# Reading the weight plan once for four tiles, in the expert tiles of a four-layer mixer with mixture-of-experts layers

## The chip, the cores and the metric

The kernel runs on one core of one Trainium2 chip. The metric is the device time of one execution in microseconds, the median of several. Three runs of the kernel before gave 3668.06, 3673.23 and 3680.43 us. One further execution was recorded by the hardware profiler; it took 3665.83 us and its trace spans 3664.3 us. All rows below come from that execution.

## The reference, cut to what matters

The input x has 4 sequences of 512 tokens with 512 channels, so 2048 tokens. Four layers are added to it one after the other, each a recurrent mix of two inputs followed by a feed-forward part:

```
x = x + L0_ffn(cond(x, f))     # 16 routed experts, top 4, and one shared, weights packed in 4 bits
x = x + L1_ffn(cond(x, f))     # 64 experts, top 8, gate and up 512 -> 192, down 192 -> 512, bf16 in this kernel
x = x + L2_ffn(cond(x, f))     # dense, quantized
x = x + L3_ffn(cond(x, f))     # 64 experts, top 8, at most 64 tokens each
expert(t) = (silu(t @ gate) * (t @ up)) @ down
```

The tokens that chose an expert have to be multiplied by that expert's three weight matrices. Which tokens these are, and so how many tiles an expert gets, is known only once the router has run on the chip.

## The kernel before

**The stages.** The program runs stage after stage, each closed by a barrier of all engines: the unpacking of layer 0's weights, the first mix, then for layers 0 and 1 a routing stage (`route_stage`), a sending stage that writes the token rows to memory sorted by expert, and a stage of expert tiles (`tiles_stage`). A long chain stage does layer 2 with what lies around it, and a last stage of expert tiles does layer 3.

**The tiles.** `tiles_stage` takes the sorted rows 128 at a time (64 in layer 3). A tile belongs to one expert. Layer 0 has 97 tiles of 17 experts in fp32, layer 1 has 192 tiles of 64 experts in bf16, layer 3 has 64 tiles of 64 experts in fp32. For a tile t, PE (TensorE) turns the rows (`turn_x`, L1440), multiplies them with gate and up weights together (`gate_up`, L1452), turns the product of the middle (`turn_mid`, L1461) and multiplies with the down weights (`down`, L1470). Between these stand, for bf16, ACT (ScalarE) with four copies and an exponential (L1494, L1502, L1504, L1512), DVE (VectorE) with an addition, a reciprocal and the copy of the result (L1541, L1544, L1558), and POOL (GpSimd) with two products and the issue of the result's write (L1388, L1391, L1420).

**The order.** Each engine runs a loop of steps, `ring_steps`. Step t of PE does: read the plan, turn_x(t+1), gate_up(t), turn_mid(t-2), down(t-3). Step t of SP (SyncE) issues transfers only: the rows of tile t+1 (L1352), the gate-and-up weights of tile t (L1364), the down weights of tile t-2 (L1374). Buffers for rows and weights form rings of four (`RING`). SP may issue the gate-and-up weights of tile t when `gate_up(t-3)` is done, and the down weights of tile d when `down(d-3)` is done. Four steps are one turn of a hardware loop (L1289).

**The plan.** In layers 0 and 1 a tile's expert is not known when the program is built. The routing stage writes a small table, the plan, into partition 0 of SBUF: one row of four int32 for each tile, with the expert, the home (which of four weight buffers holds that expert's weights: the count of experts so far, modulo 4), the home of tile t-3, and a flag "fresh" for the first tile of an expert. `Planned.read` (L411) loads one row, four values, into registers of the engine that asks. SP reads a row twice in a step, ahead of L1364 (tile t) and ahead of L1374 (tile t-2); PE reads one row in a step, ahead of turn_x. SP's weight transfers are conditional: where "fresh" is 0 the instruction is issued and moves nothing, and its semaphore is still raised. Layer 3 knows its experts beforehand and reads no plan.

**Beside it.** In layer 0 the tiles stage carries other work between its steps (the recurrent ratios of the later layers, on DVE, POOL and ACT). In layer 1 there is nothing beside the tiles.

Of the kernel before, what the change touches and what calls it, by code (L numbers as in the profile page):

```python
# [19 lines left out]
class Stage:  # L20
# [360 lines left out]
class Route:  # L381
# [2 lines left out]

    def __init__(self, routed, total, top, tile, capacity=None, seq_major=False):
        self.routed, self.total, self.top, self.tile, self.capacity, self.seq_major = routed, total, top, tile, capacity, seq_major
        self.picks = top + total - routed
        self.tiles = total if capacity else TOKENS * self.picks // tile + total  # L390
        self.slots = self.tiles * tile
        self.rows = self.slots + (tile if capacity else 0)
        self.row = DIM + 1 + routed if capacity else DIM
# [3 lines left out]

RING = 4
LAG = 3
EXPERT, HOME, OLD_HOME, FRESH = range(4)  # L400


class Planned:


    def __init__(self, nc, plan, total):
        self.nc, self.plan, self.total = nc, plan, total

    def read(self, eng, n):
        row = self.plan[0:1, bass.ds(n, 1), :].rearrange("a n f -> a (n f)")  # L410
        return self.nc.values_load_multi_w_load_instructions(  # L411
            row, engines=[eng.engine], min_val=0, max_val=self.total - 1,
            skip_runtime_bounds_check_because="the routing stage writes every field of the row within its bound")[1]

    def within(self, value, top):
        return self.nc.s_assert_within(value, 0, top, skip_runtime_bounds_check_because="the routing stage keeps it within")

    def load_of(self, eng, n):
        fields = self.read(eng, n)
        return self.within(fields[EXPERT], self.total - 1), self.within(fields[HOME], RING - 1), self.within(fields[FRESH], 1)  # L420

    def homes(self, eng, n):
        fields = self.read(eng, n)
        return self.within(fields[HOME], RING - 1), self.within(fields[OLD_HOME], RING - 1)


STEPS = P // BATCH
# [10 lines left out]
def route_stage(nc, name, r, hT, ident, ones, before, gw_dram, expert_dram, slot_of, weight_of, plan,  # L438
# [11 lines left out]
    with Stage(nc, name) as s:  # L450
# [94 lines left out]
        def _(dve):  # L545
# [42 lines left out]
            def then(ins):  # L588
                nonlocal done
                done += 1  # L590
                ins.then_inc(finish, 1)
                dve.wait_ge(finish, done)
# [34 lines left out]
                then(dve.tensor_reduce(weight_of[:, tiles, :], hot[:, :, :, :], AX.X, ALU.add))  # L627

            n_t = r.tiles
            column = lambda c: plan[:, 0:n_t, c]  # L630
            then(dve.memset(plan[:, :, :], 0))
# [4 lines left out]
            then(dve.tensor_tensor_scan(order[:, :], fresh[:, :], zero_n[:, :], -1.0, ALU.add, ALU.add))  # L636
            dve.tensor_copy(column(FRESH), fresh[:, :])
            then(dve.tensor_copy(order_i[:, :], order[:, :]))
            dve.tensor_scalar(column(HOME), order_i[:, :], RING - 1, None, ALU.bitwise_and)
            then(dve.tensor_scalar(plan[:, LAG:n_t + LAG, OLD_HOME], order_i[:, :], RING - 1, None, ALU.bitwise_and))  # L640


def send_turns(eng, tile_work, side, side_turn, turns=None):
# [652 lines left out]
def tiles_stage(nc, name, r, dtype, inner, ident, x_rows, y_rows, gu_dram, d_dram, planned=None,  # L1296
# [13 lines left out]
    joined = 2 * inner <= SEQ  # L1310
    with Stage(nc, name) as s:
        ring = lambda n, shape, d=dtype, count=RING: [s.sb(f"{n}{j}", shape, d) for j in range(count)]
        wgu, wd = s.sb("wgu", [P, RING, CT, 2 * inner], dtype), s.sb("wd", [IP, RING, IC, DIM], dtype)
# [28 lines left out]
        @block.sync  # L1342
        def _(sp):
            if side:
                side.begin_sync(sp)

            def rows(t):

                if sums is not None:
                    after(sp, facts_kept, 2 * (t.n - RING + 1))  # L1350
                s.apart(sp, x_turned, t.n - RING + 1)
                sp.dma_start(xg[t.j][:, :], x_rows[bass.ds(t.n * T, T), :]).then_inc(xg_in[t.j], 16)  # L1352

            rows(Tile(0, 0))

            def step(t, turn, k):
                ahead = t.back(-1)
                if ahead.exists(n_t):
                    rows(ahead)
                if t.exists(n_t):  # L1360
                    if planned:
                        e, at, fresh = planned.load_of(sp, t.n)
                        after(sp, gu_done, t.n - RING + 1)
                        sp.dma_start(whole(wgu, at), gu_dram[bass.ds(e, 1), :, :].rearrange("e p n -> (e p) n"), cond=fresh)\  # L1364
                          .then_inc(gu_in[t.j], 16)
                    else:
                        after(sp, gu_done, t.n - RING + 1)
                        sp.dma_start(whole(wgu, t.j), gu_dram[bass.ds(t.n, 1), :, :].rearrange("e p n -> (e p) n")).then_inc(gu_in[t.j], 16)
                d = t.back(2)
                if d.exists(n_t):  # L1370
                    if planned:
                        e, at, fresh = planned.load_of(sp, d.n)
                        after(sp, y_done, d.n - RING + 1)
                        sp.dma_start(whole(wd, at), d_dram[bass.ds(e, 1), :, :].rearrange("e p n -> (e p) n"), cond=fresh)\  # L1374
                          .then_inc(down_in[d.j], 16)
                    else:
                        after(sp, y_done, d.n - RING + 1)
                        sp.dma_start(whole(wd, d.j), d_dram[bass.ds(d.n, 1), :, :].rearrange("e p n -> (e p) n")).then_inc(down_in[d.j], 16)
# [55 lines left out]
        def _(pe):  # L1434
# [8 lines left out]
            def gate_up(t, at):  # L1443
                b = t.j % 2
                pe.wait_ge(x_kept, t.n + 1)
                pe.wait_ge(gu_in[t.j], 16 * (t.q + 1))

                after(pe, gu_kept if low else mid_done, t.n - 1)
                halves = ((ps_g, 0, 2 * inner),) if joined else ((ps_g, 0, inner), (ps_u, inner, 2 * inner))
                for ps, lo, hi in halves:  # L1450
                    for kt in range(CT):
                        last = pe.matmul(ps[b][:, 0:hi - lo], xgT[t.j][:, kt, :], home(wgu, at, kt)[:, lo:hi],  # L1452
                                         start=kt == 0, stop=kt == CT - 1)
                last.then_inc(gu_done, 1)
# [8 lines left out]

            def down(t, at):
                pe.wait_ge(m_kept, t.n + 1)
                pe.wait_ge(down_in[t.j], 16 * (t.q + 1))

                after(pe, y_kept, t.n - 1)
                for c in range(IC):
                    last = pe.matmul(ps_y[t.j % 2][:, :], midT[t.j][:, c, :], home(wd, at, c), start=c == 0, stop=c == IC - 1)  # L1470
                last.then_inc(y_done, 1)

            turn_x(Tile(0, 0))

            def step(t, turn, k):
                ahead, m, d = t.back(-1), t.back(2), t.back(LAG)
                at, d_at = planned.homes(pe, t.n) if planned else (t.j, d.j)
                if ahead.exists(n_t):
                    turn_x(ahead)
                if t.exists(n_t):  # L1480
                    gate_up(t, at)
                if m.exists(n_t):
                    turn_mid(m)
                if d.exists(n_t):
                    down(d, d_at)
# [396 lines left out]
def program(nc, x, f, cond, mix_w, mix_u, l0_router, l0_gate_up, l0_gate_up_scales, l0_down, l0_down_scales,  # L1882
# [2 lines left out]
    def scratch(name, shape, dtype=FP32):  # L1885
        return nc.dram_tensor(name, shape, dtype, kind="Internal").ap()

    r0, r1, r3 = Route(16, 17, 4, P), Route(64, 64, 8, P, seq_major=True), Route(64, 64, 8, 64, capacity=64, seq_major=True)
    l0_gu, l0_dn = scratch("l0_gate_up", [17, P, CT * 768]), scratch("l0_down", [17, P, 3 * DIM])
    l1_gu, l1_dn = scratch("l1_gate_up_bf", l1_gate_up.shape, BF16), scratch("l1_down_bf", l1_down.shape, BF16)  # L1890
    row_scale, out_scale = scratch("f8_row_scale", [2 * F8_INNER]), scratch("f8_out_scale", [DIM])
# [2 lines left out]
    with Stage(nc, "all") as a:  # L1894
# [25 lines left out]
        def sparse(s, layer, r, dtype, inner, router, gate_up, down, slot_of, weight_of, beside=None, beside_send=None):  # L1920

            ident_in = ident_bf if dtype == BF16 else ident
            x_rows, y_rows = (rows_of(layer, n, r, dtype) for n in ("x", "y"))

            step = P * ZEROS * 4 // (DIM * mybir.dt.size(dtype))
            fills = [x_rows[lo:min(lo + step, r.rows), :] for lo in range(0, r.rows, step)]
            plan = s.sb("plan", [1, r.tiles + LAG, 4], INT32)
            route_stage(nc, f"route{layer}", r, hT, ident, ones, before, router, expert_of_tile, slot_of, weight_of, plan, fills)
            send_stage(nc, f"send{layer}", r, dtype, hT, ident, slot_of, x_rows, beside_send)
            tiles_stage(nc, f"tiles{layer}", r, dtype, inner, ident_in, x_rows, y_rows, gate_up, down, Planned(nc, plan, r.total), beside)  # L1930
            return y_rows

        def places_of(s, r):
# [112 lines left out]
```

## Time and profile before

| what | value |
|---|---|
| median of three runs | 3673.23 us |
| the profiled execution | 3665.83 us, span 3664.3 us |
| expert tiles of layer 0 | about 782 to 1597 us of the span |
| expert tiles of layer 1 | about 2106 to 2640 us |
| expert tiles of layer 3 | about 3285 to 3660 us |
| busy over the span | PE 54%, PE weight load 29%, DVE 65%, ACT 29%, POOL 49% |

The busy shares are means over stages with different limits, so each stage has to be read by itself. Transfers, register loads and other work of an engine's sequencer do not count as busy. SP has no busy share at all: what it does shows only in the rows of its instructions and in its waits.

### The profile page before, as it was taken

What the parts mean: (1) busy time and instruction counts of PE and PEld (TensorE: products, weight loads), DVE (VectorE), ACT (ScalarE), POOL (GpSimd) and SP (SyncE); (2) the same over time, 40 slices, a digit from 0 to 9 for tenths busy, and PEclk for the clock granted to TensorE, in tenths of its full rate; (3) what the DMA queues carried; (4) which work ended last, traced back from release to release, by engine and by line L of the source; (5) the groups of instructions that cost most, each with busy time, mean ns of one, the idle gap of its engine ahead of it and who ended that gap; (6) DMA issues with size and microseconds to landing.
All of it is one profiled execution on the core that took longest, in us unless ns stands there. A gap on an engine that the chain in (4) does not pass through costs nothing. (4 is left out here: it accounts for less than half of the span.)

```text
span 3664.3 us, 45318 instructions
## 1 busy us (share of the span) xinstructions
PE 1972.2 (54%) x8343; PEld 1059.3 (29%) x8360; DVE 2367.4 (65%) x3312; ACT 1063.4 (29%) x1935; POOL 1797.4 (49%) x1938
## 2 busy tenths in 40 slices
PE   0000004159999999951411077777635444439997
PEld 0000002135555555531201033333313222323332
DVE  5686885138888888856575367777767777731211
ACT  0001000024444444410111056666524443421111
POOL 0003551555555555547057356555567777532332
PEclk9999998579999999985655589999956666669998
DMA  8976778444344343226723265455273222119996
GB/s 212 201 173 127 149 149 300 179 169 145 120 151 137 135 157 115 81 93 177 322 101 116 80 192 175 162 159 183 93 193 99 80 56 57 29 46 259 278 263 182
DMA packets 229974, 558.53 MB, mean 152 GB/s; under 512 B 75261, under 2 KB 100478, under 8 KB 222596
## 3 DMA queue, kind: packets, MB, share of 16 engines
q1 hardware_dynamic: 144868, 317.70, 27.4%
q0 software_dynamic: 60976, 187.20, 17.6%
q10 hardware_dynamic: 24048, 52.70, 6.0%
q8 instruction: 31, 0.51, 0.1%
q14 instruction: 51, 0.42, 0.0%
HBM read 636.95 MB, written 289.52 MB: 253 GB/s over the span
## 5 line engine op out<-in xcount | busy, mean ns | idle before, releaser
L1452 PE MATMUL tiles_ps_g<-tiles_wgu,tiles_xgT 128*128 (+1 forms) x2056 | 621.6, 440 | 47.5 <-issue 22.3
L1470 PE MATMUL tiles_ps_y<-tiles_wd,tiles_midT 128*128 (+2 forms) x1222 | 512.4, 536 | 5.8
L1835 POOL TENSOR_TENSOR all_hT<-all_hT 128x512 f32<-128x512 f32 x192 | 327.8, 1717 | 77.9 <-DVE all_hT L1774 70.4
L1452 PEld LDWEIGHTS tiles_ps_g<-tiles_wgu,tiles_xgT 128*128 128x128 f32 (+2 forms) x2056 | 284.0, 145 | 250.0 <-issue 138.8
L1494 ACT ACTIVATE tiles_xgT<-tiles_ps_x 128x512 bf16<-128x512 bf16 (+2 forms) x353 | 196.9, 558 | 428.1 <-PE tiles_ps_x L1440 427.7
L1420 POOL DMA_DIRECT2D l_y_rows<-tiles_y x289 | 164.3, 568 | 315.0 <-DVE tiles_y L1558 295.4
L732 POOL DMA_INDIRECT l_x_rows<-send_rows,send_picked x208 | 213.0, 1024 | 139.4 <-DVE send_picked L700 76.3
L1452 PE MATMUL tiles_ps_u<-tiles_wgu,tiles_xgT 128*128 x776 | 266.1, 486 | 0.0
L1544 DVE RECIPROCAL tiles_den<-tiles_den 128x192 bf16<-128x192 bf16 x192 | 259.8, 1353 | 6.6
L1470 PEld LDWEIGHTS tiles_ps_y<-tiles_wd,tiles_midT 128*128 128x128 f32 (+2 forms) x1222 | 170.6, 151 | 169.8 <-issue 148.7
L1506 ACT ACTIVATE tiles_sil<-tiles_ps_g 128x384 f32<-128x384 f32 (+1 forms) x161 | 68.2, 424 | 509.4 <-PE tiles_ps_u L1452 341.3
L1405 POOL DMA_INDIRECT out_rows<-tiles_y,tiles_ids x64 | 91.2, 1425 | 252.8 <-DMA out_rows<-tiles_y,tiles_ids 196.4
L503 PE MATMUL route_ps_lgT<-all_hT,route_gw 128*16 (+3 forms) x64 | 37.2, 736 | 318.0 <-DMA route_gw<-in_l_router 318.0
L1388 POOL TENSOR_TENSOR tiles_sil<-tiles_den,tiles_gu 128x192 bf16<-128x192 bf16 x192 | 104.0, 542 | 200.8 <-DVE tiles_den L1544 196.7
L921 POOL DMA_INDIRECT l_x_rows<-chain_rows,chain_picks x128 | 149.2, 1165 | 78.2 <-issue 48.7
L1452 PEld LDWEIGHTS tiles_ps_u<-tiles_wgu,tiles_xgT 128*128 128x128 f32 x776 | 147.7, 190 | 102.5
L1758 DVE RECIPROCAL all_hT<-all_hT 128x512 f32<-128x512 f32 x48 | 160.9, 3353 | 7.4 <-DVE all_hT L1756 5.9
L1774 DVE TENSOR_TENSOR_SCAN all_hT<-all_hT,all_decay 128x511 f32<-128x511 f32 x96 | 164.2, 1711 | 0.0
L1547 DVE TENSOR_TENSOR tiles_mid<-tiles_sil,tiles_ps_g 64x192 f32<-64x192 f32 x64 | 22.1, 346 | 214.5 <-ACT tiles_sil L1506 214.5
L109 PE MATMUL factors_tf_ps<-factors_condT,all_ones 128*128 128x4 f32 x2 | 0.6, 366 | 284.1 <-DMA factors_condT<-in_cond 284.1
L184 POOL DMA_DIRECT2D l_gate_up_bf<-in_l_gate_up x16 | 9.0, 560 | 287.7 <-PEq L35 287.7
L1440 PE MATMUL tiles_ps_x<-all_ident_bf,tiles_xg 128*128 128x128 bf16 x768 | 78.6, 228 | 126.5 <-issue 82.2
(302 smaller groups left out, 4617.4 us busy)
## 6 DMA issues: line engine op xcount, KB each, us to landing
tiles_wgu<-l_gate_up SPq DMA_DIRECT2D x97, 1536.0 KB
tiles_wd<-l_down SPq DMA_DIRECT2D x97, 768.0 KB
tiles_wgu<-l_gate_up_bf SPq DMA_DIRECT2D x192, 384.0 KB
l_x_rows<-route_zeros SPq DMA_DIRECT2D x24, 2048.0 KB, 29.7
tiles_wgu<-in_l_gate_up SPq DMA_DIRECT2D x64, 768.0 KB
tiles_wd<-l_down_bf SPq DMA_DIRECT2D x192, 192.0 KB
l_gate_up<-unpack_gate_up_out ACTq DMA_DIRECT2D x68, 384.0 KB
tiles_xg<-l_x_rows SPq DMA_DIRECT2D x97, 256.0 KB, 2.7
```

Source lines behind the costliest of these rows:

```text
L732: pool.indirect_dma_start(x_rows, off, rows[j][:, :], None).then_inc(sent[j], 16)
L921: pool.indirect_dma_start(x_rows, bass.IndirectOffsetOnAxis(ap=picks[i % 3][:, k:k + 1], axis=0), rows[i % 3][:, :], None, bounds_check=r_ ...
L1388: pool.tensor_tensor(sil[t.j][:, :], den[t.j][:, :], gu[t.j][:, 0:inner], ALU.mult).then_inc(gated, 1)
L1405: pool.indirect_dma_start(sums, bass.IndirectOffsetOnAxis(ap=ids[d.j][:, :], axis=0), y[d.j][:, :], None, compute_op=ALU.add).then_inc(sum ...
L1420: pool.dma_start(y_rows[bass.ds(d.n * T, T), :], y[d.j][:, :]).then_inc(y_out[d.j], 16)
L1452: last = pe.matmul(ps[b][:, 0:hi - lo], xgT[t.j][:, kt, :], home(wgu, at, kt)[:, lo:hi], start=kt == 0, stop=kt == CT - 1)
L1470: last = pe.matmul(ps_y[t.j % 2][:, :], midT[t.j][:, c, :], home(wd, at, c), start=c == 0, stop=c == IC - 1)
L1494: act.activation(xgT[t.j][:, :, :], ps_x[:, :, :], ACT.Copy).then_inc(x_kept, 1)
L1544: dve.reciprocal(den[t.j][:, :], den[t.j][:, :]).then_inc(chain, 1)
L1758: dve.reciprocal(self.df, self.df).then_inc(self.finish, 1)
L1774: dve.tensor_tensor_scan(bwd[:, SEQ - 2::-1], data[:, SEQ - 1:0:-1], rate.broadcast_to([P, SEQ - 1]), 0.0, ALU.add, ALU.mult).then_inc(sel ...
L1835: add = lambda a, b: pool.tensor_tensor(a, a, b, ALU.add).then_inc(self.sums, 1)
```

## The change

Three things change. First, the plan becomes two tables: `loads` with three int32 for each tile (expert, fresh, home) and `places` with two (home, and the home of tile t-3). Second, PE reads four rows of `places` at once, eight values, in the first step of each turn, in layers 0 and 1. Third, layer 1 gets eight homes in place of four, and with them SP works "together": it reads four rows of `loads` at once, twelve values, in the first step of a turn, and in step t issues both weight transfers of tile t, one behind the other, on the same semaphore and behind the one wait for `gate_up(t-3)`. The transfer of the down weights in step t for tile t-2, its wait on `down` and its semaphore are gone there, and PE's `gate_up(t)` waits until both weights have landed. Layer 0 keeps four homes and SP's two reads in a step, now of three values each.

```diff
+    def loads_of(self, eng, n, count):
+        v = self.read(eng, self.loads, n, count)
+        bounded = lambda k: (self.within(v[3 * k + EXPERT], self.total - 1), self.within(v[3 * k + LOAD_HOME], self.count - 1),
+                             self.within(v[3 * k + FRESH], 1))
+        return [bounded(k) for k in range(count)]
...
     def load_of(self, eng, n):
-        fields = self.read(eng, n)
-        return self.within(fields[EXPERT], self.total - 1), self.within(fields[HOME], RING - 1), self.within(fields[FRESH], 1)
+        return self.loads_of(eng, n, 1)[0]
 
     def homes(self, eng, n):
-        fields = self.read(eng, n)
-        return self.within(fields[HOME], RING - 1), self.within(fields[OLD_HOME], RING - 1)
+        v = self.read(eng, self.places, n, RING)
+        return [(self.within(v[2 * k + HOME], self.count - 1), self.within(v[2 * k + OLD_HOME], self.count - 1)) for k in range(RING)]
...
-            dve.tensor_scalar(column(HOME), order_i[:, :], RING - 1, None, ALU.bitwise_and)
-            then(dve.tensor_scalar(plan[:, LAG:n_t + LAG, OLD_HOME], order_i[:, :], RING - 1, None, ALU.bitwise_and))
+            dve.tensor_scalar(column(LOAD_HOME), order_i[:, :], r.homes - 1, None, ALU.bitwise_and)
+            dve.tensor_scalar(places[:, 0:n_t, HOME], order_i[:, :], r.homes - 1, None, ALU.bitwise_and)
+            then(dve.tensor_scalar(places[:, LAG:n_t + LAG, OLD_HOME], order_i[:, :], r.homes - 1, None, ALU.bitwise_and))
...
+        together, homes = planned is not None and r.homes > RING, r.homes if planned else RING
+        wgu, wd = s.sb("wgu", [P, homes, CT, 2 * inner], dtype), s.sb("wd", [IP, homes, IC, DIM], dtype)
...
                     if planned:
-                        e, at, fresh = planned.load_of(sp, t.n)
+                        if together and t.j == 0:
+                            loads[:] = planned.loads_of(sp, t.n, RING)
+                        e, at, fresh = loads[t.j] if together else planned.load_of(sp, t.n)
                         after(sp, gu_done, t.n - RING + 1)
                         sp.dma_start(whole(wgu, at), gu_dram[bass.ds(e, 1), :, :].rearrange("e p n -> (e p) n"), cond=fresh)\
                           .then_inc(gu_in[t.j], 16)
+                        if together:
+                            sp.dma_start(whole(wd, at), d_dram[bass.ds(e, 1), :, :].rearrange("e p n -> (e p) n"), cond=fresh)\
+                              .then_inc(gu_in[t.j], 16)
...
-                if d.exists(n_t):
+                if not together and d.exists(n_t):
...
-                pe.wait_ge(gu_in[t.j], 16 * (t.q + 1))
+                pe.wait_ge(gu_in[t.j], (32 if together else 16) * (t.q + 1))
...
-                pe.wait_ge(down_in[t.j], 16 * (t.q + 1))
+                if not together:
+                    pe.wait_ge(down_in[t.j], 16 * (t.q + 1))
...
-                at, d_at = planned.homes(pe, t.n) if planned else (t.j, d.j)
+                if planned and t.j == 0:
+                    places[:] = planned.homes(pe, t.n)
+                at, d_at = places[t.j] if planned else (t.j, d.j)
...
-    r0, r1, r3 = Route(16, 17, 4, P), Route(64, 64, 8, P, seq_major=True), Route(64, 64, 8, 64, capacity=64, seq_major=True)
+    r0, r1, r3 = Route(16, 17, 4, P), Route(64, 64, 8, P, seq_major=True, homes=8), Route(64, 64, 8, 64, capacity=64, seq_major=True)
```

## Rows read from the trace of the kernel before

**Rows 1.** Busy time by stretch: the tiles stages of layers 0, 1 and 3.
```profile
core 0: us, PE busy (x) PEld busy (x) DVE busy (x) ACT busy (x) POOL busy (x), PEclk, DMA share, GB/s
782.00:1597.00 815.00, 814.19 (x2771) 465.96 (x2772) 689.97 (x586) 337.63 (x472) 456.39 (x347) 1.00 0.37 127
2108.00:2640.00 532.00, 385.35 (x2302) 196.85 (x2302) 414.77 (x574) 329.25 (x768) 316.43 (x574) 0.95 0.51 163
```

**Rows 2.** SP's waits, layer 0's tiles: total us, times, longest.
```profile
SPq L1374 <- PE tiles_ps_y L1470: 546.0, 93, 8.1
```

**Rows 3.** SP's waits in layer 1's tiles, 2110 to 2630 us.
```profile
SPq L1364 <- PE tiles_ps_g L1452: 1.0, 5, 0.2
SPq L1374 <- PE tiles_ps_y L1470: 0.4, 2, 0.2
```

**Rows 4.** SP's transfers in order of time, one loop turn: start us, us.
```profile
2606.77 0.35 SPq L1352 DMA_DIRECT2D tiles_xg<-l_x_rows  x1
2607.96 0.08 SPq L1364 DMA_DIRECT2D tiles_wgu<-l_gate_up_bf  x1
2608.87 0.08 SPq L1374 DMA_DIRECT2D tiles_wd<-l_down_bf  x1
2609.22 0.35 SPq L1352 DMA_DIRECT2D tiles_xg<-l_x_rows  x1
2610.53 0.08 SPq L1364 DMA_DIRECT2D tiles_wgu<-l_gate_up_bf  x1
2611.33 0.08 SPq L1374 DMA_DIRECT2D tiles_wd<-l_down_bf  x1
...
2617.22 0.35 SPq L1352 DMA_DIRECT2D tiles_xg<-l_x_rows  x1
```

**Rows 5.** By source line, 2110 to 2630 us: duration ns min/median/max.
```profile
L411 SPq TENSOR_LOAD <-ffn_plan x377: 292/299/617, 2110.2 to 2629.3; - x189
L411 SPq FUSED_REGOPS  x270: 46/52/93, 2125.7 to 2622.8; - x135
L411 PEldq TENSOR_LOAD <-ffn_plan x189: 327/332/742, 2111.9 to 2628.6; - x189
L1364 SPq DMA_DIRECT2D tiles_wgu<-l_gate_up_bf x189: 82/93/358, 2110.9 to 2629.9; - x189
L1352 SPq DMA_DIRECT2D tiles_xg<-l_x_rows x189: 327/349/366, 2109.9 to 2628.9; - x189
DMA to landing us min/median/max: 1.9/2.2/4.1
```

**Rows 6.** PE's waits in the same stretch: total us, times, longest.
```profile
PE tiles_ps_x L1440 <- issue: 82.2, 147, 1.1
PE tiles_ps_x L1440 <- DMA tiles_xg<-l_x_rows: 15.0, 23, 1.0
PE tiles_ps_g L1452 <- DMA tiles_wgu<-l_gate_up_bf: 4.6, 7, 1.2
```

**Rows 7.** PE in order of time, one step and the next one's start.
```profile
2301.63 0.38 PE L1440 MATMUL tiles_ps_x<-all_ident_bf,tiles_xg 128*128 128x128 bf16 x4 [0.42 <-issue]
2301.89 0.82 PE L1452 MATMUL tiles_ps_g<-tiles_wgu,tiles_xgT 128*128 x4
2302.67 0.28 PE L1461 MATMUL tiles_ps_m<-all_ident_bf,tiles_mid 128*96 128x128 bf16 x2
2303.01 0.60 PE L1470 MATMUL tiles_ps_y<-tiles_wd,tiles_midT 96*128 x2
2304.01 0.38 PE L1440 MATMUL tiles_ps_x<-all_ident_bf,tiles_xg 128*128 128x128 bf16 x4 [0.39 <-issue]
```

**Rows 8.** DVE's reciprocals in order of time, near the stage's start.
```profile
2120.60 1.35 DVE L1544 RECIPROCAL tiles_den<-tiles_den 128x192 bf16<-128x192 bf16 x1
...
2124.90 1.35 DVE L1544 RECIPROCAL tiles_den<-tiles_den 128x192 bf16<-128x192 bf16 x1
...
2126.98 1.35 DVE L1544 RECIPROCAL tiles_den<-tiles_den 128x192 bf16<-128x192 bf16 x1
```

**Rows 9.** DVE in the routing stages: duration ns min/median/max.
```profile
L631 DVE MEMSET ffn_plan<- x2: 392/550/708, 642.5 to 1848.0; 1x400 int32 x1, 1x780 int32 x1
L639 DVE TENSOR_SCALAR ffn_plan<-route_order_i x2: 242/282/323, 656.4 to 1850.6; 1x97 int32<-1x97 int32 x1, 1x192 int32<-1x192 int32 x1
```

**Rows 10.** DMA issues over the span, layer 3's down weights: KB each, us to landing.
```profile
tiles_wd<-in_l_down SPq DMA_DIRECT2D x64, 384.0 KB, 5.9
```

More of the change, by code:

```diff
@@ L381, with __init__ @@
 class Route:
-    def __init__(self, routed, total, top, tile, capacity=None, seq_major=False):
+    def __init__(self, routed, total, top, tile, capacity=None, seq_major=False, homes=4):
+        self.homes = homes
         self.routed, self.total, self.top, self.tile, self.capacity, self.seq_major = routed, total, top, tile, capacity, seq_major
@@ L399, with __init__, read @@
 LAG = 3
-EXPERT, HOME, OLD_HOME, FRESH = range(4)
+EXPERT, FRESH, LOAD_HOME = range(3)
+HOME, OLD_HOME = range(2)
 class Planned:
[L406 to L410, printed above, removed]
+    def __init__(self, nc, plan, r):
+        self.nc, self.total, self.count = nc, r.total, r.homes
+        self.loads, self.places = plan
+    def read(self, eng, plan, n, count):
+        rows = plan[0:1, bass.ds(n, count), :].rearrange("a n f -> a (n f)")
         return self.nc.values_load_multi_w_load_instructions(
-            row, engines=[eng.engine], min_val=0, max_val=self.total - 1,
+            rows, engines=[eng.engine], min_val=0, max_val=self.total - 1,
             skip_runtime_bounds_check_because="the routing stage writes every field of the row within its bound")[1]
@@ L629, in _ @@
             n_t = r.tiles
-            column = lambda c: plan[:, 0:n_t, c]
-            then(dve.memset(plan[:, :, :], 0))
+            loads, places = plan
+            column = lambda c: loads[:, 0:n_t, c]
+            dve.memset(loads[:, :, :], 0)
+            then(dve.memset(places[:, :, :], 0))
             dve.wait_ge(experts_in, 16)
@@ L1312, in tiles_stage @@
         ring = lambda n, shape, d=dtype, count=RING: [s.sb(f"{n}{j}", shape, d) for j in range(count)]
-        wgu, wd = s.sb("wgu", [P, RING, CT, 2 * inner], dtype), s.sb("wd", [IP, RING, IC, DIM], dtype)
+        together, homes = planned is not None and r.homes > RING, r.homes if planned else RING
+        wgu, wd = s.sb("wgu", [P, homes, CT, 2 * inner], dtype), s.sb("wd", [IP, homes, IC, DIM], dtype)
         xg, xgT = ring("xg", [T, r.row]), ring("xgT", [P, CT, T])
@@ L1352, in rows @@
                 sp.dma_start(xg[t.j][:, :], x_rows[bass.ds(t.n * T, T), :]).then_inc(xg_in[t.j], 16)
+            loads = []
             rows(Tile(0, 0))
@@ L1471, in down @@
                 last.then_inc(y_done, 1)
+            places = []
             turn_x(Tile(0, 0))
@@ L1926, in sparse @@
             fills = [x_rows[lo:min(lo + step, r.rows), :] for lo in range(0, r.rows, step)]
-            plan = s.sb("plan", [1, r.tiles + LAG, 4], INT32)
+            plan = s.sb("loads", [1, r.tiles + RING, 3], INT32), s.sb("places", [1, r.tiles + LAG + RING, 2], INT32)
             route_stage(nc, f"route{layer}", r, hT, ident, ones, before, router, expert_of_tile, slot_of, weight_of, plan, fills)
             send_stage(nc, f"send{layer}", r, dtype, hT, ident, slot_of, x_rows, beside_send)
-            tiles_stage(nc, f"tiles{layer}", r, dtype, inner, ident_in, x_rows, y_rows, gate_up, down, Planned(nc, plan, r.total), beside)
+            tiles_stage(nc, f"tiles{layer}", r, dtype, inner, ident_in, x_rows, y_rows, gate_up, down, Planned(nc, plan, r), beside)
             return y_rows
```

## The prediction

> **What bounds the kernel now.** I read the stretches first, because the change touches two of the three tiles stages. In layer 0's tiles PE is busy for 814.19 of 815 us at the full granted clock [rows 1]: matmuls end to end. In layer 1's tiles nobody looks full: PE 385 of 532 us, DVE 415, ACT 329, POOL 316. So that stage is limited either by waits going round between engines or by something without a busy share. The next view is therefore that of SP's waits. In layer 0 SP waits 546 us for PE [rows 2]: it has time there. In layer 1 its two lines wait 1.0 and 0.4 us in 520 us [rows 3]. SP issues one set of transfers for each tile and could be three tiles ahead; a queue that hardly ever has to wait for room is itself the slowest member. The order of time shows how it spends a tile [rows 4]: from one row transfer to the same of the fourth tile after it 2617.22 - 2606.77 = 10.45 us pass, 2.61 us a tile, and in this turn no weights are moved at all (the weight issues take 0.08 us). The mean over the stretch is 520 us for 189 tiles, 2.75 us or 11.0 us a turn; the rest of the difference is weight transfers that do run: such an issue takes 0.35 us against 0.09 for a skipped one [rows 5], and 64 experts x 2 x 0.26 = 33 us over 192 tiles is 0.17 us a tile. PE agrees: its longest idle sums stand in front of turn_x, 82.2 us "issue", which is its own sequencer reading the plan, and 15.0 us for rows that SP issued late [rows 6].
>
> **SP's turn after the change (layer 1).** A read is one TENSOR_LOAD of 0.30 us, in 270 of 377 cases with register arithmetic of 0.05 us [rows 5]. The stretch from a skipped L1364 to L1374, 0.80 to 0.91 us [rows 4], holds one read, the address arithmetic, the transfer, and gaps of about 0.04 us between instructions; I price a read with its gaps at 0.40 us. Of 8 reads in a turn 7 go: 2.8 us. Everything else of the second transfer stays, so the number of transfers does not change; four waits go, but they cost nothing when they are satisfied, as they are [rows 3]. The one read left takes twelve values in place of four. The trace has no such load. Its bounds: it is no faster than the 0.30 us of a load of four and, if it is done in portions of four, costs at most three such loads, 0.90 us. I take 0.80, near the upper end since the amount is threefold: +0.5 us. The turn is then 11.0 - 2.8 + 0.5 = 8.7 us, 2.17 us a tile (2.05 with 0.30 us, 2.20 with 0.90 us).
>
> **PE's step.** One step without a wait for data lasts 2304.01 - 2301.63 = 2.38 us, and 0.39 to 0.42 us of it is the sequencer's read ahead of turn_x [rows 7]. Three of four steps lose it, 2.38 - 0.75 x 0.42 = 2.07 us; the fourth pays up to a second load of 0.33 us for the eight values [rows 5], 0.08 us a tile. That makes 2.07 to 2.15 us. PE does not need the removal to be faster than SP was, but it needs it not to be the next bound at 2.38.
>
> **What is late next.** DVE. Early in the stage, while SP still had its first tiles in hand, reciprocals follow each other at 2.08 us (2124.90 to 2126.98) and over three tiles at 2.13 (2120.60 to 2126.98) [rows 8]. So SP 2.17, PE 2.07 to 2.15, DVE 2.08 to 2.13: three engines end within 0.1 us of each other, and in such a ring each one's late step is paid by the others, since SP's steps differ by 0.5 us between a tile with fresh weights and one without. I take 2.30 us: 0.13 above the slowest member and well below the 2.75 of now. The gain is (2.75 - 2.30) x 189 = 85 us. Nothing else runs beside these tiles, and the stage ends in a barrier, so the gain shows in full.
>
> **Both weights together.** gate_up(t) now waits for the down weights too. Their issue stands 0.5 us (skipped) or 0.75 us (moved) behind that of gate and up. The landing of 192 KB is not shown by itself; it lies between 2.2 us (128 KB of rows) [rows 5] and 5.9 us (384 KB of fp32 down weights in layer 3) [rows 10]. It is hidden if SP is a tile or more ahead, 2.3 us for each tile; at present gate_up has to wait for weights 7 times, 4.6 us in all [rows 6]. With SP and the others nearly equal, SP's lead is sometimes short; part of my 0.13 us is for this. Uncovered it would cost about 1 us on each of 64 first tiles; that end is a rival below. The eight homes only make room: home modulo 8 cannot be in use by `down` when the load is issued, and they cost no time.
>
> **Small costs.** At the start of the stage the twelve-value read and two down transfers (0.5 to 0.75 us each) stand ahead of the first tiles' rows: +2 us. The routing stages get one memset and one tensor_scalar more, 0.4 to 0.7 and 0.24 to 0.32 us [rows 9], the memset's work being split, so about +0.5 us a layer, 1 us. Layer 0: SP's reads of three values and PE's of eight cost nothing or gain nothing, because SP waits 546 of 815 us [rows 2] and PE's sequencer reads while the array works through queued matmuls without a gap [rows 1]; without that cover the eight-value read would cost at most 0.33 us in each of 25 turns, 8 us. Layer 3 has no plan: 0.
>
> **The sum.** -85 + 2 + 1 = -82 us on the profiled 3665.8 us gives 3584. The median of the runs lies 7.4 us above the profiled execution, so about 3591; I say 3590.
>
> **A rule against it.** One load of four values takes 0.299 us here, 0.075 us a value [rows 5]. The Trainium skill (Runtime: NRT & Kernel Launch, section "Instruction fetch mechanics") says that register loads take about 200 ns for each register even in bulk. As an estimate by that page a read of twelve would take 2.4 us and SP's turn 10.3 us. The trace disagrees for four values in a row, but does not show how twelve go.
>
> **The rivals.**
> A. As forecast, 2.15 to 2.45 us a tile: 3562 to 3618 us. For it: rows 3, 4 and 8.
> B. A long read costs by the value more than the short one shows. If each of twelve values took half of a present load, 0.15 us, the read would be 1.8 us and with PE's eight values 1.2 us: SP's turn 8.2 + 1.5 = 9.7 us, 2.43 us a tile; SP alone is then the slowest, so that I add only 0.05: 3673 - 0.27 x 189 + 3 = 3625 us. Against it: 0.075 us a value. By the page's figure above, an estimate, SP would come to 2.58 us and the time to about 3644 us.
> C. The other side: the values come one at a time, each at the price of a whole load, 12 x 0.299 = 3.6 us on SP and 8 x 0.332 = 2.7 us on PE. SP's turn is then 8.2 + 3.3 = 11.5 us, 0.5 us more than now, 2.87 us a tile: 48 turns x 0.5 + 3 = 27 us slower, 3700 us. The change turns into a loss from a read of 0.3 + 2.8 = 3.1 us on. Against it: four values already come in one load of 0.30 us.
> D. SP is relieved but the ring isn't: waits for late matmuls, middles and copies that hid behind SP now come out, and the tile takes 2.45 to 2.65 us: 3618 to 3655. For it: DVE is at 78% and PE at 73% of the stretch [rows 1], and three engines have nearly equal needs.
> E. Down weights late on first tiles: SP has no lead, 64 x 1 us = 64 us come back, 3655 us. For it: the transfers stand closer to their use than before; against it: a ring that lets SP be three tiles ahead, 6.9 us, more than the 5.9 us of the largest bound.
> F. The change doesn't do what it says: SP's twelve values come as several instructions. Then the time is that of B or C.
>
> **How the numbers follow.** A 0.68, B 0.09, C 0.03, D 0.12, E 0.05, a sum of small things that leaves nothing 0.03. The likeliest is A. The range goes from A's low end, 3562, up through B and nearly all of D, to 3650; E and C are left out above. A measurement of this kernel tells about 0.3%, 11 us, from no change. Faster by more than that: A, B, D and most of E, 0.92. Within it: 0.05. Slower: C and a part of the last, 0.03.
>
> **What would show it.** Right: SP's waits on `gate_up` grow from 1.0 us to tens of us or more in the stretch, L411 on SP shows 48 loads of under 1 us; the "issue" sum ahead of turn_x falls from 82 us to about a quarter; the layer 1 stage shortens from 532 to about 450 us; layer 0 stays at 815 us. Wrong: SP still without waits (B, C or F; the duration of L411 tells which), gate_up waiting for tiles_wd for more than 30 us (E), or DVE with idle time ahead of L1541 as large as now, 0.5 us a tile, while SP waits (D). A stretch of layer 0 that moves by more than 8 us would mean that the cover there was misread.

## The result, and where the time went

The changed kernel takes 3632.88 us (median of 4 runs, 3631.22 to 3640.78), the kernel before 3671.19 us beside it. The ratio is 0.9894 with a 95% interval of 0.9878 to 0.9909: 38 us faster, where 83 us were forecast. The time lies inside the stated range, but less than half of the forecast gain came.

First the stretches, as in [rows 1] (the columns are those named there):

```profile
782.00:1597.00 815.00, 815.00 (x2772) 465.92 (x2771) 689.92 (x586) 337.44 (x471) 456.33 (x347) 1.00 0.37 126
2108.00:2606.00 498.00, 384.88 (x2304) 200.93 (x2304) 398.31 (x576) 328.20 (x768) 316.54 (x576) 0.92 0.56 176
```

Layer 0's tiles did not move: PE is busy for all 815 us. Layer 1's tiles went from 532 to 498 us, with the same instructions on the compute engines. The granted clock of TensorE, third from the end of the row, fell from 0.95 to 0.92. That belongs to the answer.

SP's waits in layer 1's tiles of the changed kernel (2110 to 2595 us; total us, times, longest), for [rows 3]:

```profile
SPq L57 <- PE tiles_ps_x L1458: 64.0, 66, 4.1
SPq L1379 <- PE tiles_ps_g L1470: 9.4, 28, 1.8
```

From 1.4 to 73 us: SP is ahead and waits for room. L57 is the wait for a free buffer of rows, until `turn_x` of an earlier tile is done, and it makes 64.0 us of the sum; the wait on `gate_up`, which the prediction named, makes 9.4. Its own need is now (485 - 73) / 188, about 2.19 us a tile. The register loads in the same stretch, by source line (duration ns min/median/max), for [rows 5]:

```profile
L414 PEldq TENSOR_LOAD <-ffn_places x49: 588/765/1087, 2111.5 to 2598.9; - x49
L414 SPq TENSOR_LOAD <-ffn_loads x48: 749/757/1177, 2109.4 to 2582.8; - x48
```

And PE's waits, for [rows 6]:

```profile
PE tiles_ps_x L1458 <- issue: 61.7, 46, 1.7
PE tiles_ps_m L1479 <- POOL tiles_mid L1409: 35.7, 50, 2.6
PE tiles_ps_g L1470 <- DMA tiles_wd<-l_down_bf: 1.7, 1, 1.7
```

The "issue" idle ahead of turn_x was 82.2 us in 147 places, and was forecast to fall to about a quarter. It is 61.7 us in 46 places: once a turn, and 1.34 us each time. Late weights are nothing, 1.7 us in all. The order of time on DVE shows who pays for the gap (start us, us):

```profile
2400.76 1.35 DVE L1566 RECIPROCAL tiles_den<-tiles_den 128x192 bf16<-128x192 bf16 x1
...
2402.84 1.35 DVE L1566 RECIPROCAL tiles_den<-tiles_den 128x192 bf16<-128x192 bf16 x1
...
2406.42 0.21 DVE L1563 TENSOR_SCALAR tiles_den<-tiles_sil 128x192 bf16<-128x192 bf16 x1 [1.68 <-ACT tiles_sil L1526]
2406.66 1.35 DVE L1566 RECIPROCAL tiles_den<-tiles_den 128x192 bf16<-128x192 bf16 x1
```

One tile takes 2.08 us, the next 3.82. Over the whole stage the distance of two reciprocals is 2.08 us at the median for three of the four tiles of a turn, just DVE's own work as in [rows 8], and 3.57 us at the median for the tile at the turn boundary. PE in the same stretch:

```profile
2401.95 0.60 PE L1489 MATMUL tiles_ps_y<-tiles_wd,tiles_midT 96*128 x2
2404.14 0.38 PE L1458 MATMUL tiles_ps_x<-all_ident_bf,tiles_xg 128*128 128x128 bf16 x4 [1.58 <-issue]
2404.47 0.82 PE L1470 MATMUL tiles_ps_g<-tiles_wgu,tiles_xgT 128*128 x4
```

From the start of `down` to the next `turn_x` 2.19 us pass. One step earlier the same two stand at 2399.36 and 2399.80, 0.44 us apart. In between lie the loop's branch and the read of eight values. Averaged over the turns of the stage, PE's queue puts 1.81 us between the start of its last weight load before the branch and the start of the first one after it, of which 0.79 is the read.

For the comparisons below I use the stage by itself, from the first to the last of DVE's 192 reciprocals (the two times in each row), since the rest of the program varies by ten us and more from one execution to the next. Before and after:

```profile
L1544 DVE RECIPROCAL tiles_den<-tiles_den x192: 1352/1353/1355, 2114.1 to 2636.3; 128x192 bf16<-128x192 bf16 x192
```
```profile
L1566 DVE RECIPROCAL tiles_den<-tiles_den x192: 1352/1353/1355, 2118.0 to 2599.7; 128x192 bf16<-128x192 bf16 x192
```

522.2 us became 481.7, so 10.94 us a turn of four tiles became 10.09 (length divided by 191, times 4).

### The profile page after: what moved, and what is told of

Read it like the earlier page. It is cut to its first block and busy times, and to the rows that moved or that the text cites. A ratio compares the mean times of both kernels' runs of the same rounds, so it can differ in the third digit from the quotient of the medians.

```text
span 3630.7 us, 44214 instructions
## 1 busy us (share of the span) xinstructions
PE 1975.8 (54%) x8343; PEld 1066.5 (29%) x8360; DVE 2352.3 (65%) x3316; ACT 1062.7 (29%) x1935; POOL 1796.7 (49%) x1938
## 5 line engine op out<-in xcount | busy, mean ns | idle before, releaser
L1534 ACT ACTIVATE tiles_midT<-tiles_ps_m 96x256 bf16<-96x256 bf16 (+2 forms) x353 | 134.8, 382 | 18.2 <-PE tiles_ps_m L1479 15.3
```

The lines of the kernel that those rows point to most:

```text
L1534: act.activation(midT[t.j][:, :, :], ps_m[:, :, :], ACT.Copy).then_inc(m_kept, 1)
```

## Experiments

All variants differ from the kernels only in layer 1's tiles and the plans. Where a_sp_only, b_pe_only and l_eight_homes also change what layer 0 reads, PE stays busy there for 813 to 814 of 815 us. The theory, called theory 1: what is left is PE's long step at the turn boundary, and the ring of engines has no slack to swallow it. The rivals: SP or the transfers still pace the tiles, or TensorE's clock does.

| kernel | what | median us | ratio to before (95%) | us a turn |
|---|---|---|---|---|
| before | | 3671 to 3676 | 1 | 10.94 |
| after | the change | 3632.9 | 0.9894 (0.9878 to 0.9909) | 10.09 |
| b_pe_only | PE reads four rows, SP as before | 3678.5 | 1.0011 (0.9999 to 1.0024) | 10.94 |
| a_sp_only | SP together, PE reads each step | 3635.7 | 0.9879 (0.9862 to 0.9896) | 9.95 |
| d2_pe_two_reads | one more read on PE in a turn | 3683.4 | 1.0024 (1.0010 to 1.0037) | 11.05 |
| e2_sp_two_reads | one more read on SP in a turn | 3649.6 | 0.9926 (0.9908 to 0.9945) | 10.19 |
| c_pe_late | branch and read behind gate_up | 3607.0 | 0.9803 (0.9786 to 0.9819) | 9.47 |
| h_read_apart | read two steps from the branch | 3602.0 | 0.9802 (0.9778 to 0.9826) | 9.25 |
| g_pe_carried | both: apart and behind gate_up | 3594.1 | 0.9778 (0.9762 to 0.9795) | 9.16 |
| i_two_small | two reads of four values | 3604.1 | 0.9801 (0.9785 to 0.9817) | 9.32 |
| k_busy_gap | matmuls fill PE's gap | 3630.3 | 0.9869 (0.9848 to 0.9889) | 9.90 |
| l_eight_homes | b_pe_only with eight homes | 3681.9 | 1.0016 (1.0006 to 1.0026) | 10.94 |

### The two halves of the change

b_pe_only, against the changed kernel (and SP's rows padded to four values):

```diff
-... seq_major=True, homes=8)
+... seq_major=True)
```

> PE alone: PE reads four rows at once (eight values), SP reads and issues as before the change, four homes in layer 1, plan rows of SP padded to four values. Both theories: SP remains the slowest member, 2.7 to 2.75 us a tile, 3660 to 3680 us, within 0.3% of the kernel before; SP's waits in the stage stay under 5 us. If PE's reads had been what paced the tiles, it would be 3630 us or less.

Measured: no change, 3678.5 us. SP's waits in the stage are again 1.4 us in all. Here the boundary gap is present (3.54 us at the median between the reciprocals there) and costs nothing extra, as SP covers it: the other tiles take up the time. TensorE's clock was at 1.2 GHz for 113 us of this stage, against 51 us in the kernel before, and that cost nothing either. So SP was the bound, as [rows 3] had it, and PE's half alone brings nothing.

a_sp_only, with rows of `places` padded to four values:

```diff
-                if planned and t.j == 0:
-                    places[:] = planned.homes(pe, t.n)
-                at, d_at = places[t.j] if planned else (t.j, d.j)
+                at, d_at = planned.homes(pe, t.n) if planned else (t.j, d.j)
```

> SP alone: SP reads twelve values once a turn and issues both weights together into eight homes, PE reads one plan row in every step as before (row of four values, 0.33 us each). Theory 1 (what is left after the change is PE's long step at the turn boundary, where the loop branch and the read of eight values stand together in a ring of dependences over three tiles that has no slack): the lump is spread, each step pays about 0.4 us, some 2.40 us a tile without a long gap each fourth tile, 3605 to 3620 us, faster than the changed kernel. Theory 2 (PE's reading once for four is a gain, and the rest is SP's or the transfers' doing): slower than the changed kernel, 3645 to 3660 us.

Measured: 3635.7 us, between the two expectations, and equal to the changed kernel. The whole gain of the change is SP's. That PE reads once for four tiles moved its cost from every step (tiles of 2.26 to 2.32 us at the median, 3.02 at the boundary) into one (2.08 three times, 3.57 at the boundary), and brought nothing on top. My figure of 3605 to 3620 us missed: the branch with one read of 0.33 us beside it costs 0.94 us over 2.08, already two thirds of the boundary gap, and the three other reads are not free.

### Is it PE's boundary, or SP?

The first attempt failed as an experiment. In two kernels a second read was added whose values nothing used; it is not among their instructions.

> The changed kernel with PE's read of eight values in layer 1 done twice at each turn boundary (the first result is not used). Theory 1: each turn grows by the whole second read, 0.6 to 0.8 us, times 47 turns: 28 to 38 us, 3661 to 3671 us. Theories 2 and 3: PE has slack there, under 8 us, 3631 to 3641 us.

> The changed kernel with SP's read of twelve values done twice a turn (the first is not used), 0.76 us more for SP in each of 47 turns. Theory 1 (SP has 1.5 us of waits in a turn now, so it is no longer the bound): under 8 us, 3631 to 3641 us. Rival (SP is still what paces): 36 us, 3669 us.

They ran at 3646.3 us (0.9917, 0.9900 to 0.9933) and 3642.6 us (0.9907, 0.9885 to 0.9929), 10.23 and 10.14 us a turn, and say nothing on the question. They say something else: the changed kernel's reads and matmuls from another build, and each beside other runs of the kernel before, come out 10 to 13 us slower, 5 to 8 us by the ratio. Whether the build or the chip does that is open. About 29 to 38 us, 0.8 to 1.1%, is what the change is worth. Differences below some 12 us between two kernels are not read as effects here unless the stage shows them by itself.

The mended versions use both reads:

```diff
+                    if together and t.j == 0:
+                        first, second = planned.homes(pe, t.n), planned.homes(pe, t.n)
+                        places[:] = first[:2] + second[2:]
```

> The changed kernel with two reads of eight values on PE at each turn boundary in place of one (the first serves steps 0 and 1 of the turn, the second steps 2 and 3), so one more TENSOR_LOAD of 0.6 to 0.8 us in each turn. Theory 1 (the delay at the boundary is paid in full because the ring's slack is used up): 47 x 0.6 to 0.8 us = 28 to 38 us slower than the changed kernel, 3661 to 3680 us. Rival (PE has slack at the boundary): under 8 us.

> The changed kernel with two reads of twelve values on SP in each turn in place of one, both used, 0.76 us more of SP's time in a turn. SP waits 73 us in 483 us of the stage, 1.5 us a turn. Theory 1 (SP is no longer the bound): under 10 us, 3631 to 3645 us. Rival (SP still paces): 36 us, 3669 us.

PE's second read makes it 3683.4 us, 50 us more than the recorded changed kernel and 37 to 41 more than its two other builds; the whole gain is gone, and more than the 28 to 38 us expected. By the stage it is 0.96 us a turn for a read whose median is 0.62 us; the low clock, shown below, lasts twice as long here and can be the rest:

```profile
L1570 DVE RECIPROCAL tiles_den<-tiles_den x192: 1352/1353/1355, 2121.8 to 2649.3; 128x192 bf16<-128x192 bf16 x192
L414 PEldq TENSOR_LOAD <-ffn_places x78: 587/618/1061, 2115.7 to 2540.0; - x78
```

SP's second read, 0.755 us a turn, makes the stage 486.4 us long, against 481.7 in the recorded changed kernel and 488.6 and 484.3 in its two other builds: 5 us or nothing. Its total of 3649.6 us lies 5 us above the upper end expected, but 8.5 us of it lie ahead of the stage (its first reciprocal starts at 2126.5 us). So PE's queue has no slack at the boundary and SP's has. Theory 1 stands, and the rival that SP still paces falls.

### Moving the delay

c_pe_late turns PE's loop in layer 1 by half a step. The order of the work is the same; the branch and the read now follow gate_up:

```diff
+            if together:
+                turn_x(Tile(0, 1))
+                gate_up(Tile(0, 0), 0)
...
                 if m.exists(n_t):
                     turn_mid(m)
                 if d.exists(n_t):
                     down(d, d_at)
+                if together and t.back(-2).exists(n_t):
+                    turn_x(t.back(-2))
+                if together and ahead.exists(n_t):
+                    gate_up(ahead, at)
```

> The changed kernel with PE's loop in layer 1 turned by half a step: the same order of PE's work, but the turn boundary and the read of eight values lie behind gate_up and ahead of turn_mid, where matmuls are still running and PE waits for the middle anyway. Theory 1: the long gap at each fourth tile goes nearly wholly, DVE becomes the bound with 2.08 us a tile, 2.10 to 2.25 us on the mean, 3550 to 3580 us. Theory 2 (late weights or SP): unchanged, 3625 to 3640 us. Theory 3 (TensorE's stretches at the low clock make the long gaps): unchanged or a little better, 3615 to 3635 us.

Measured: 3607.0 us, 26 us better than the changed kernel, but not the 53 to 83 us of theory 1. Three tiles take 2.08 to 2.11 us at the median, and one 3.19:

```profile
PE tiles_ps_m L1480 <- issue: 52.9, 46, 1.2
PE tiles_ps_x L1459 <- DMA tiles_xg<-l_x_rows: 28.7, 1, 28.7
PE tiles_ps_m L1480 <- POOL tiles_mid L1410: 25.6, 46, 2.0
```

These are PE's waits from 2115 to 2560 us. The gap now stands ahead of turn_mid, 1.15 us long. gate_up's matmuls cover only the first part of it. The read also got shorter there, 0.592 us against 0.765, and the clock was low in one stretch of 6.8 us in place of 16 stretches, so the 26 us are not the cover's alone.

g_pe_carried also takes the read away from the branch. It stands behind gate_up of the second step, and its eight values go into registers kept over the boundary:

```diff
+                kept = [pe.alloc_register(f"{name}_place{n}") for n in range(2 * RING)]
+                def fetch(n):
+                    pe.reg_load(kept, planned.places[0:1, bass.ds(n, RING), :].rearrange("a n f -> a (n f)"))
...
+                if together and t.j == 1:
+                    fetch(t.n + 1)
```

> As c_pe_late, and the read of eight values moved away from the loop branch: it stands behind gate_up of the second step of a turn and goes into registers that are carried over the boundary. Theory 1 (one delay of PE's queue longer than the cover of gate_up's matmuls is paid in full, a shorter one is free): branch and read each have a cover of their own, the gap at one tile in four falls from 1.1 us to 0.3 us or less, 2.08 to 2.20 us a tile, bound by DVE or SP, 3560 to 3585 us. Rival (the extra 1.1 us in c_pe_late is the branch alone, say a fetch of instructions): 3600 to 3610 us as c_pe_late.

h_read_apart has the same `fetch` but keeps the order of the changed kernel, so that the read stands ahead of turn_x, with nothing over it:

> The changed kernel in its own order, but with the read of eight values at the end of the second step of a turn (ahead of turn_x, where nothing covers it) and the branch alone at the boundary, values carried in registers. Theory 1: the sum of the delays is the same and none has a cover, only the small slack of the ring of three tiles (about 0.2 us each) is used twice: 3615 to 3635 us. Rival (it is the length of the single lump that costs, since TensorE's clock falls after it): 3595 us or less.

```profile
L1586 DVE RECIPROCAL tiles_den<-tiles_den x192: 1352/1353/1355, 2121.4 to 2558.7; 128x192 bf16<-128x192 bf16 x192
```
```profile
L1579 DVE RECIPROCAL tiles_den<-tiles_den x192: 1352/1353/1356, 2118.7 to 2560.3; 128x192 bf16<-128x192 bf16 x192
```

437.3 and 441.6 us, so 3594.1 and 3602.0 us. Both miss what was expected, one from each side: g lies 9 us above its interval, h 13 us below. At the median, h pays 0.18 us for the branch and 0.71 for the read, 0.9 together, where the changed kernel pays 1.49 at one place. The read itself is not shorter in h:

```profile
L1498 PEldq TENSOR_LOAD <-ffn_places x48: 589/842/1117, 2117.4 to 2554.8; - x48
```

The delays in PE's queue can be read from the traces: the median time from the end of the last weight load ahead of a branch or a read to the start of the next one, less the 0.26 to 0.28 us that the same place takes without them. What is paid is the distance of reciprocals over 2.08 us, at the median:

| kernel | delays in PE's queue in a turn, us | paid, us |
|---|---|---|
| after | 1.41 | 1.49 |
| c_pe_late | 1.26 | 1.11 |
| h_read_apart | 0.55 and 1.02 | 0.18 and 0.71 |
| g_pe_carried | 0.56 and 0.74 | 0.09 and 0.71 |
| a_sp_only | three times 0.50, and 1.05 | 0.18 to 0.24, and 0.94 |

That is the finding: the delays don't add up. One of 1.4 us costs its full length; 0.55 and 1.02 us, two steps apart, are longer together and cost some 0.6 us less. That gate_up lies over the read (g) hardly helps any more. Part of the whole time saved is the clock's (one low stretch in h, 16 in the changed kernel), but the turns at the full clock alone, 9.20 us in h against 9.76, show the same.

i_two_small splits further: two aligned reads of four values, behind gate_up of steps 0 and 2.

```diff
-                if together and t.j == 1:
+                if together and t.j in (0, 2):
                     fetch(t.n + 1)
```

> As g_pe_carried, but PE's read of eight values split in two aligned reads of four (0.33 us each), behind gate_up of steps 0 and 2, none at the loop branch. Theory 1 in its second form (every single delay of PE's queue is forgiven up to some 0.3 to 0.5 us and only what lies above is paid, so many short delays are cheap and one long one is not): 2.10 to 2.20 us a tile, with SP's own need of 2.17 us as the next bound, 3565 to 3585 us. Rival (delays simply add, whatever their length: 0.66 us of reads a turn against 0.59): as g_pe_carried, 3590 to 3600 us.

Measured: 3604.1 us, 9.32 us a turn; no better than g. The second form of theory 1, that every single delay is forgiven up to 0.3 to 0.5 us, is wrong as a general rule: the three delays here, 0.51, 0.51 and 0.58 us, cost 1.00 us together, and the one of 1.41 us in the changed kernel was forgiven nothing. A reading that fits c, g, h and i is that the ring needs a tile or two to get back what a delay took; in i both reads stand one step from the branch. But a_sp_only has a delay in every step, and each is still forgiven some 0.1 to 0.3 us, which speaks against it. What decides how much is forgiven stays open.

### How much is the clock?

In the changed kernel's profile TensorE is granted 2.4 GHz in most of the stage, and 1.2 GHz in 16 stretches of 58 us together. One of them, busy times by stretch as in [rows 1]:

```profile
2402.50:2405.50 3.00, 1.36 (x11) 0.79 (x10) 2.21 (x4) 0.69 (x2) 2.44 (x6) 0.99 0.89 272
2405.50:2409.00 3.50, 3.50 (x16) 1.91 (x15) 2.11 (x3) 2.21 (x6) 1.29 (x3) 0.52 0.66 196
```

Ahead of the fall, PE was busy for 1.36 of 3.00 us: the boundary gap shown above. Of 44 turns the 16 that touch such a stretch last 10.89 us on the mean, the others 9.76. With two reads on PE (d2) there are 32 such stretches, 120 us; in h, where no gap is as long, there is one of 3.4 us. k_busy_gap fills the gap:

```diff
+                if together and t.j == RING - 1:
+                    for _ in range(4):
+                        pe.matmul(filler[:, :, :], ident[:, :], ident[:, :].unsqueeze(1).broadcast_to([P, CT, P]), start=True, stop=True)
```

> The changed kernel with four extra matmuls of 512 columns on PE at the end of each turn in layer 1's tiles (constants into an unused PSUM buffer, the product is never read), so that the array works, some 0.9 us, while PE's queue does the loop branch and the read. It adds no work to any other engine and takes no wait away. In the changed kernel 16 of 44 turns touch a stretch in which TensorE's clock is granted at half, and last 10.89 us on the mean against 9.76 for the others. Theory A (the low clock is a cost of its own, brought on by the idle gap at the turn boundary): the low stretches go nearly all, the turns last 9.8 to 9.9 us, 12 to 18 us less in all, 3615 to 3624 us. Theory B (the low clock falls where a turn is long anyway and costs nothing by itself): 3630 to 3645 us. Theory C (the filler delays turn_x): above 3650 us.

The low stretches go, all but two of 3.4 us (third from the end of each row: 0.98 with the filler, 0.93 without; 2115 to 2590 us, the kernel with the filler first):

```profile
2115.00:2590.00 475.00, 403.13 (x2438) 203.09 (x2438) 385.25 (x560) 323.30 (x751) 306.01 (x557) 0.98 0.58 182
```
```profile
2115.00:2590.00 475.00, 373.85 (x2242) 195.57 (x2242) 385.56 (x558) 319.44 (x748) 305.30 (x555) 0.93 0.57 179
```

The stage is 472.7 us long (2126.2 to 2598.9), against 481.7, 488.6 and 484.3 in the three builds of the changed kernel: 9 to 16 us less. That is near theory A's 12 to 18 us. The whole time, 3630.3 us, lies in theory B's interval by itself; it is 3 us under the recorded changed kernel and 10 under the mean of the three builds; this execution reached the stage 8 us later (2126.2 against 2118.0). With the total alone this could not have been decided. The boundary tile still takes 3.57 us at the median: the clock is the smaller part, the gap the larger.

### What lies outside the stage

Outside of the 192 reciprocals the profiled executions take 3664.3 - 522.2 = 3142.1 us before and 3630.7 - 481.7 = 3149.0 after, and up to 3166 in the variants, with the same instructions there. Only b_pe_only, with four homes, had 3144. So l_eight_homes asks whether the eight homes cost something elsewhere (like b_pe_only it has SP's rows padded to four values):

```diff
-        together, homes = planned is not None and r.homes > RING, r.homes if planned else RING
+        together, homes = False, r.homes if planned else RING
```

> b_pe_only (PE reads four rows at once, SP reads and issues as before the change) with eight homes for layer 1's weights in place of four, nothing else. Outside layer 1's tiles, from the first to the last reciprocal, the kernel before and b_pe_only (four homes) take 3142 and 3144 us of their profiled span, the changed kernel and all its variants with eight homes 3149 to 3166 us, with the same instructions there. If the eight homes bring this about: 3149 us or more outside, 3680 to 3695 us in all. If it comes with SP's or PE's new code or with the tiles being faster, not with the homes: 3141 to 3146 us outside, 3670 to 3682 us in all.

```profile
L1566 DVE RECIPROCAL tiles_den<-tiles_den x192: 1352/1353/1355, 2118.9 to 2641.2; 128x192 bf16<-128x192 bf16 x192
```

The stage is 522.3 us as with four homes, the rest 3154.1 us of a span of 3676.4: by the profile it would be the homes. The medians don't bear that out: 3681.9 against 3678.5 us of b_pe_only, with overlapping intervals. The profiled execution of b_pe_only was the shortest of its ten (3668.3), and that of the kernel before lay 5 us under its median. So the low numbers outside may be those of single short executions. A cost of the homes of some 3 us is neither shown nor excluded.

## Why the prediction was wrong

**SP bound before.** Right, by b_pe_only and a_sp_only and by SP's waits after.

**SP's turn after, 2.17 us a tile.** Right: about 2.19 us. The read of twelve values was taken at 0.80 us and measured 0.757. Rivals B, C and F are out by that row. The Trainium skill (Runtime: NRT & Kernel Launch, section "Instruction fetch mechanics") has about 200 ns for each register, in bulk too, for loads that go out to memory and back; here the plan lies in SBUF and twelve values took 0.063 us each, so the trace disagrees. In one read at the start of i_two_small, where the eight values begin 8 bytes into the table, it agrees:

```profile
L1501 PEldq TENSOR_LOAD <-ffn_places x97: 330/336/408, 2122.4 to 2568.0; - x97
L414 PEldq TENSOR_LOAD <-ffn_places x1: 1947/1947/1947, 2119.3 to 2119.3; - x1
```

Eight values took 1.947 us there, 0.24 each, and four aligned ones 0.336 us. The changed kernel's first read of eight, at the table's start, took 0.589 us. It is a single read, so that the offset is the cause is likely and not shown.

**DVE's 2.08 us.** Right, and reached: it is the median of three tiles in four.

**PE's step, 2.07 to 2.15 us. This step failed.** I took the boundary step's extra as at most 0.33 us for the longer read and spread it over four tiles, 0.08 us each. It is one delay of 1.4 us, branch and read together, and DVE stands still for it. The sign was the "issue" sum ahead of turn_x: forecast at about a quarter of 82 us, measured at 61.7, and the stage took 498 us and not about 450. I had also read 2.38 us for a step of PE from a place without a loop branch [rows 7], so the branch was in no term at all. It was there before too, covered by SP, as b_pe_only shows. A mean over four steps is the right measure only where a queue can be ahead; PE can't: where its queue waits, it waits for a middle that DVE and POOL have just made (35.7 us in 50 places, above).

**The surcharge, 0.13 us a tile or 0.5 us a turn.** It was the only term that could hold the boundary. The forecast was 9.2 us a turn. Turns at the full clock last 9.76, 0.56 more: the boundary. The low stretches add 1.13 us in 16 of 44 turns, 0.41 us a turn on the mean. Times 47 turns that makes 26 + 19 = 45 us, and 85 - 40.5 = 44.5 us of the stage's gain are missing. The 19 us are an upper end for the clock, since turns picked by a low clock may be long for other reasons too: with the gap filled the stage was 9 to 16 us shorter, which leaves 28 to 36 us to the boundary. That a longer idle gap on PE brings down its clock was no term of the sum and no rival.

**Both weights together.** Right: 1.7 us of waiting, no rival E. **Small costs:** I had 3 us; the profiles show 7 us more outside the stage, of which some 5 may be the kernel before's short execution. **Layer 0:** 815 us, unmoved, though its reads became slower in a way that I had not priced: SP's rows of three values, 12 bytes apart, take 0.681 us at the median instead of 0.299. SP's 546 us of waits [rows 2] cover that. The changed kernel's reads, and those of b_pe_only, where the same rows are padded to four values:

```profile
L414 SPq TENSOR_LOAD <-ffn_loads x188: 661/681/1765, 782.8 to 1584.3; - x188
```
```profile
L414 SPq TENSOR_LOAD <-ffn_loads x190: 292/299/964, 781.8 to 1586.2; - x190
```

**The rivals.** D's time, 3618 to 3655 us, and its tile of 2.45 to 2.65 us (measured 2.52) are what came, at a chance of 0.12. D had the kind of loss right: a wait that hid behind SP came out. It did not have the place: D spoke of matmuls, middles and copies, and what came out is the loop's branch and read on PE. What I listed as the sign of D, DVE idle ahead of L1541 while SP waits, is what the trace shows, but once in four tiles and not in each. B's time by the page, 3644 us, leaves out the 0.05 us a tile that B itself adds; with it, it would be 3653.

## What to carry to other kernels

When the slowest queue is relieved, look at the longest single step of each other queue, and at the loop's own branch, not at means over a turn: with a short ring of dependences behind it a delay of 1.4 us in one step was paid in full, and the same work put two steps apart cost some 40% less (0.89 against 1.49 us). Merging small reads saved time only on the queue that paced (all of the gain was SP's); on a queue without slack the merged read belongs away from the branch, which together with SP's half gave the fastest kernel here, g_pe_carried, 3594 us or 2.2% under the kernel before. Keep rows that registers are loaded from at 16 bytes or multiples: padding from three values to four took a read from 0.681 to 0.299 us.

## What the runs showed of the hardware

Reads of plan rows from SBUF, in whole portions of 16 bytes, cost: four values 0.30 us on SP and 0.33 on PE, eight 0.59 on PE at the least, twelve 0.757 on SP. Three values in rows 12 bytes apart took 0.681 us, more than twice the four. None took under 0.661, not even those whose row starts at a multiple of 16 bytes in the table, so where a row starts does not explain it alone. PE's read of eight values took 0.592 us behind queued matmuls, but 0.77 to 0.84 at the median ahead of turn_x; why was not tested. And TensorE's clock: gaps of 1.3 us at each boundary went with 16 stretches at 1.2 GHz in one stage, gaps filled or split with one or two.
